# Issuing score and transposed-score matmuls of the first attention in pairs on TensorE

## The chip, the cores and the metric

The kernel runs on one core of one Trainium2 chip. The metric is the device time of one execution in microseconds (us); lower is better. Everything the kernel does is one program: five engines (TensorE, here PE; VectorE, DVE; ScalarE, ACT; GpSimd, POOL; and SyncE, SP, which issues DMAs) run their own instruction streams in order and meet at semaphores.

## The reference

A block of four residual layers on `x` of shape (8, 512, 128): attention "a" with 8 query heads and 2 key/value groups, a mixture of 8 experts with the two best taken per token, attention "b" with rotary positions, and the same mixture again. The change touches attention "a" alone:

```python
q = (x @ wq).reshape(Bq, Tq, N_KV, N_REP, HEAD_DIM)        # x is layer-normed
k = jnp.einsum('bkhl,ld->bkhd', (x @ wk_down).reshape(...), wk_up)
v = jnp.einsum('bkhl,ld->bkhd', (x @ wv_down).reshape(...), wv_up)
scores = jnp.einsum('bqhrd,bkhd->bhrqk', q, k) * scale
scores = jnp.where(causal, scores, jnp.finfo(scores.dtype).min)
probs = jax.nn.softmax(scores, axis=-1)
y = jnp.einsum('bhrqk,bkhd->bqhrd', probs, v)
return y.reshape(Bq, Tq, N_HEADS * HEAD_DIM) @ wo
```

## The kernel before

The program has five stages in a row: `attention_a`, the expert steps, `attention`, the expert steps again, and the combination. In `attention_a` the work is cut into 16 *quads*: one batch of 512 tokens and one key/value group, with four heads. A quad has ten *slots* (GROUPS = 10). A slot is one bank of scores of up to 512 columns: position j = 0 to 3 is the last query tile of head j against all keys, j = 4 to 7 two smaller tiles of one head, j = 8 and 9 one tile of two heads.

Each slot is worked twice on TensorE. `scores`, called S here, computes scores with queries on the partitions (line 421) and adds the causal mask by a second matmul of an identity with the mask (line 424); DVE reduces the bank to a row maximum (lines 669 to 676), in one or two instructions. When the ten maxima of a quad are there, TensorE turns them over (`max_t`), ACT copies them and a DMA puts them into the stacked queries. `scores_t`, called T here, then computes the same scores transposed, with the maximum already subtracted (line 437), and ACT takes the exponential into the probabilities (line 569); POOL clears the masked corner (line 817). S and T have two banks each: S of a slot waits until DVE has reduced the slot two before (`s_free`), T of a slot until ACT has taken the exponential of the slot two before (`st_free`).

Every engine walks the same hand-written list of steps, tau from -48 to 201. At step tau TensorE issues S of slot tau + 16 (LEAD = 16), then T of slot tau, then, where they are due, a piece of the values product and the bank rounds:

- `values`, called V0 to V5 here: the sums and the products of the probabilities with v, for a quad q at steps 10q + 11 to 10q + 16, one piece a step (line 455; weights of 128 rows by 32 columns).
- `bank_round`: the projections and other small products that share two banks, at fixed steps of each batch. For the steps of the text: `q0` at steps that are 6 modulo 20 and `q1` at 16 modulo 20 (line 476), `k` at 13 (line 480), `v` at 9 (line 483), `xt` at 0 (line 470), `fin` at 10 (line 492), `rt` at 1, `logit` at 3, `count` at 11, and `max_t` of each quad at 5 modulo 10.

ACT and DVE follow in the same steps. At step 6 (or 16) ACT takes the exponential of that step's slot, at step 16 it also normalises the next batch (`norm`, line 559, four instructions, which wait for DVE's Newton steps of step 15, and these wait for ACT's logarithm and exponential behind those of V3's sums), and then copies the q round (line 543). DVE at step tau first reduces the S of slot tau + 16, then does its other work of that step; at step 6 (or 16) that is the lower half of q, `q_lo` (line 640), which waits for ACT's copy. Only then comes step 7 (or 17) with the reduction of its own slot and then `yT` (line 693).

The stacked queries and keys reach SBUF by DMAs that SP issues from step 10q - 20 on; S of a position j below 4 waits for them by a semaphore of its own for each head. From step 144 on no S is left, and from step 160 on no T.

Of the kernel before, what the change touches and what calls it, by code (L numbers as in the profile page):

```python
# [16 lines left out]
P = 128  # L17
# [3 lines left out]
TPB = SEQ // P  # L21
# [33 lines left out]
def make_constants():  # L55

    c = {}
    c["ident"] = np.eye(P, dtype=np.float32)
    q, k = np.arange(P)[:, None], np.arange(P)[None, :]
    c["causal"] = np.where(k > q, np.float32(MASKED), np.float32(0)).astype(np.float32)  # L60
    c["before"] = (q < k).astype(np.float32)
    sel = np.zeros((HB, HB, P), np.float32)
    for h in range(HB):
        sel[h, h] = 1
    c["select"] = sel
    theta = np.exp((np.log(np.float32(ROPE_BASE)) * np.arange(DB // 2, dtype=np.float32)
                    / np.float32(DB)).astype(np.float64)).astype(np.float32)
    args = (theta[:, None] * np.arange(SEQ, dtype=np.float32)[None, :]).astype(np.float64)
    scale = DB ** -0.25
    c["rope_cos"] = np.tile(np.cos(args) * scale, (2 * HB, 1)).astype(np.float32)  # L70
    sin = np.sin(args) * scale
    c["rope_sin"] = np.tile(np.concatenate([-sin, sin]), (HB, 1)).astype(np.float32)
    c["rank_rev"] = np.tile(np.repeat(np.arange(E, 0, -1, dtype=np.float32), TPB), (P, 1))
    c["rank"] = np.tile(np.arange(E, 0, -1, dtype=np.float32), (P, TPB))
    c["region"] = np.tile(np.arange(E, dtype=np.float32) * REGION, (P, 1))
    carry = np.ones((E, TPB), np.float32)
    carry[:, 0] = 0
    c["carry"] = np.tile(carry.reshape(1, -1), (P, 1))
    c["step_no"] = np.repeat(np.arange(STEPS, dtype=np.float32), E)[None, :]
    t, p = np.arange(NT)[None, None, :], np.arange(P)[:, None, None]  # L80
    c["dest"] = (np.arange(2)[None, :, None] * TOKENS + t * P + p).astype(np.uint32).view(np.int32)
    pad = np.zeros((P, XROW), np.float32)
    pad[:, D] = np.full(P, NOWHERE, np.uint32).view(np.float32)
    c["pad"] = pad
    return c
# [7 lines left out]
def wait(eng, s, value):  # L93

    if not isinstance(value, int) or value > 0:
        eng.wait_ge(s, value)
# [15 lines left out]
def build(nc, io):  # L112
# [11 lines left out]
    with ctx:  # L124
# [87 lines left out]
        def attention_a():  # L212
# [3 lines left out]
            NQ = BATCH * G  # L216
            KS = 3 * DV
            KX = KS + 1
            GROUPS = 10
            LEAD = 16  # L220
# [19 lines left out]
            def quad_at(tau, offset):  # L240
                q, rest = divmod(tau - offset, GROUPS)
                return q if rest == 0 and 0 <= q < NQ else None
# [9 lines left out]
            def round_at(tau):  # L252
                return [(w, n) for t, w, n in rounds if t == tau]
# [5 lines left out]
            with on:  # L259
# [73 lines left out]
                def stack_count(h, q):  # L333

                    return 16 * (6 if h == 0 else 3) * (q + 1)
# [17 lines left out]
                causal, before = (prob_own[:, 3 * H * D + k * P:3 * H * D + (k + 1) * P] for k in range(2))  # L353
# [44 lines left out]
                def pe_program(pe):  # L398
# [5 lines left out]
                    def fold_values():  # L404
                        for h in range(H):
                            j, c = h % QUAD, h // QUAD
                            mm = pe.matmul(ps_z[DV * j:DV * j + DV, bass.ts(c, D)], wvu, wo_r[:, h, :], start=True, stop=True)
                        mm.then_inc(w_folded, 1)

                    def scores(q, j):  # L410
                        slot, out = GROUPS * q + j, ps_s[(GROUPS * q + j) % 2]
                        k = q % RING_S
                        if j < QUAD:
                            pe.wait_ge(stacked[j], stack_count(j, q))
                        if q == 0 and j == 0:
                            pe.wait_ge(masks_set, 1)
                        wait(pe, s_free, slot - 1)
                        tiles = ([(j, 3, 0)] if j < QUAD else [(j - QUAD, 2, 0), (j - QUAD, 0, 3 * P)] if j < 2 * QUAD else
                                 [(2 * (j - 2 * QUAD) + a, 1, 2 * P * a) for a in range(2)])
                        for h, qt, col in tiles:  # L420
                            pe.matmul(out[:, col:col + (qt + 1) * P], q_stack[0:KS, k, h, bass.ts(qt, P)],  # L421
                                      k_stack[0:KS, k, 0:(qt + 1) * P], start=True, stop=True)
                        for h, qt, col in tiles:
                            mm = pe.matmul(out[:, col + qt * P:col + (qt + 1) * P], ident_r[:], causal_r[:],
                                           start=False, stop=True, skip_group_check=True)
                        mm.then_inc(s_full, 1)

                    def scores_t(q, j):
                        slot, out = GROUPS * q + j, ps_st[(GROUPS * q + j) % 2]
                        k = q % RING_S  # L430
                        if j == 0:
                            pe.wait_ge(max_in, 16 * (q + 1))
                        wait(pe, st_free, slot - 1)
                        tiles = ([(j, 0, 0)] if j < QUAD else [(j - QUAD, 1, 0), (j - QUAD, 3, 3 * P)] if j < 2 * QUAD else
                                 [(2 * (j - 2 * QUAD) + a, 2, 2 * P * a) for a in range(2)])
                        for h, kt, col in tiles:
                            mm = pe.matmul(out[:, col:col + (TPB - kt) * P], k_stack[0:KX, k, bass.ts(kt, P)],
                                           q_stack[0:KX, k, h, kt * P:SEQ], start=True, stop=True)
                        mm.then_inc(st_full, 1)

                    def values(q, piece):

                        b, g = divmod(q, G)
                        sums, kts = ((True, (0,)), (False, (0,)), (True, (1,)), (True, (2, 3)), (False, (1,)), (False, (2, 3)))[piece]
                        out = ps_z if sums else ps_y
                        if piece == 0:
                            pe.wait_ge(masked, GROUPS * (q + 1))
                            pe.wait_ge(v_ready, b + 1)
                            if q == 0:
                                pe.wait_ge(w_ready, 2)  # L450
                            wait(pe, y_ready, q)
                        for kt in kts:
                            for h in range(QUAD):
                                left = ones[:] if sums else v[:, b % RING_V, kt * G + g, :]
                                mm = pe.matmul(out[h * DV:(h + 1) * DV, kt * P:SEQ], left, head_prob(q, h, kt),
                                               start=(kt == 0), stop=(kt == TPB - 1), skip_group_check=True)
                        if kts[-1] == TPB - 1:
                            mm.then_inc(z_full if sums else y_full, 1)
# [53 lines left out]
                        mm.then_inc(m_full, 1)  # L512

                    for tau in range(FIRST, LAST):
                        if 0 <= tau + LEAD < GROUPS * NQ:
                            scores(*divmod(tau + LEAD, GROUPS))
                        if 0 <= tau < GROUPS * NQ:
                            scores_t(*divmod(tau, GROUPS))
                        for piece in range(6):
                            q = quad_at(tau, 11 + piece)  # L520
                            if q is not None:
                                values(q, piece)
                        for w, n in round_at(tau):
                            bank_round(w, n)
                        if tau == FOLD:
                            fold_values()
# [1401 lines left out]
```

## Time and profile before

| | us |
|---|---|
| median of 3 runs (lowest to highest) | 1292.59 (1288.27 to 1296.24) |
| the profiled execution's own time | 1291.31 |
| its span, from the first to the last instruction | 1289.6 |
| steps 0 to 159 of the first attention | about 47.7 to 344.7 of the span |
| rest of the first attention and start of the experts | about 344.7 to 402 |
| mean granted TensorE clock over the span | 0.837 of full |

TensorE is busy for 79% of the whole span, DVE for 60%, ACT for 38% and POOL for 34%. The stages follow each other, so a microsecond more or less between 47.7 and 344.7 moves all that comes after. The granted clock stands at one of two levels, 1.2 and 2.4 GHz, written as 0.50 and 1.00 of full speed; a window that holds both shows a mean. In the rows below a matmul's duration is modelled and includes the way through the array, so the distance from one start to the next is the better measure of what it costs TensorE.

### The profile page before, as it was taken

How to read it: one execution, taken by the hardware profiler on the slowest of the kernel's cores; microseconds unless marked ns; L12 is line 12 of the kernel's file. 1: busy time of each engine (PE TensorE's matmuls, PEld its weight loads, DVE VectorE, ACT ScalarE, POOL GpSimd, SP SyncE). 2: the span in 40 equal slices, each digit the busy share in tenths (PEclk: the TensorE clock that was granted, in tenths of full speed). 3: DMA queues.
4: the chain of work that ended last, by engine and by line, in shares of the span. 5: the costliest groups of instructions: out<-in, count | busy, mean ns of one | idle time of the engine just before them, and what ended most of it. 6: DMA issues, size and time to landing. Idle time of an engine off the chain costs nothing. (4 is left out here: it accounts for less than half of the span.)

```text
span 1289.6 us, 22985 instructions
## 1 busy us (share of the span) xinstructions
PE 1016.7 (79%) x5984; PEld 747.7 (58%) x5985; DVE 770.2 (60%) x2286; ACT 483.8 (38%) x1071; POOL 434.3 (34%) x574
## 2 busy tenths in 40 slices
PE   5899999999734999999447887788773199999980
PEld 3655656556323888888324554454452088888870
DVE  4556866667362666666354657656665366666655
ACT  2455545545522555555102211222121055555540
POOL 0123445555561333333212233334433223333330
PEclk8788998889856999999767856777766599999995
DMA  5222232332211111111131213221120111111106
GB/s 152 75 73 66 72 85 77 83 83 73 69 34 38 45 43 43 40 42 45 52 80 40 57 51 82 71 76 33 51 65 19 42 38 43 41 43 42 41 23 195
DMA packets 82413, 78.17 MB, mean 61 GB/s; under 512 B 15295, under 2 KB 60106, under 8 KB 82344
## 3 DMA queue, kind: packets, MB, share of 16 engines
q1 hardware_dynamic: 69416, 58.38, 18.0%
q0 software_dynamic: 8704, 16.87, 4.0%
q10 hardware_dynamic: 4224, 2.10, 0.6%
q8 instruction: 31, 0.51, 0.2%
q14 instruction: 38, 0.31, 0.1%
HBM read 28.71 MB, written 21.18 MB: 39 GB/s over the span
## 5 line engine op out<-in xcount | busy, mean ns | idle before, releaser
L1799 POOL DMA_INDIRECT by_token<-sb_y_out,sb_to_row x144 | 141.4, 982 | 334.5 <-DVE sb_y_out L1791 303.4
L1748 PE MATMUL ps_ey<-sb_w_all,sb_h_hi 128*128 x576 | 144.1, 282 | 3.5 <-DVE sb_y_out L1791 3.5
L1749 PE MATMUL ps_ey<-sb_w_all,sb_h_lo 128*128 x576 | 144.1, 283 | 0.0
L1776 DVE TENSOR_TENSOR sb_h_lo<-ps_eh,sb_h_hi 128x512 fp32r<-128x512 f32 x144 | 99.6, 692 | 48.7 <-ACT sb_h_hi L1759 48.6
L1782 DVE SCALAR_TENSOR_TENSOR sb_h<-ps_eg,sb_up 128x512 f32<-128x512 f32 x144 | 99.6, 692 | 26.0 <-PE ps_eg L1740 9.3
L1748 PEld LDWEIGHTS ps_ey<-sb_w_all,sb_h_hi 128*128 128x128 f32 x576 | 108.8, 189 | 10.0 <-issue 4.4
L1749 PEld LDWEIGHTS ps_ey<-sb_w_all,sb_h_lo 128*128 128x128 f32 x576 | 109.1, 189 | 6.0
L1546 POOL DMA_INDIRECT gathered<-sb_rows_b,sb_at_row_b x64 | 63.6, 994 | 109.4 <-DVEq L1487 92.3
L1766 ACT COPY sb_y_low<-ps_ey 128x128 f32<-128x128 f32 x144 | 38.2, 265 | 161.8 <-PE ps_ey L1749 161.8
L1762 ACT COPY sb_up<-ps_eu 128x512 f32<-128x512 f32 x144 | 84.6, 588 | 18.3 <-PE ps_eu L1737 2.8
L1791 DVE TENSOR_TENSOR sb_y_out<-ps_ey,sb_y_low 128x128 f32<-128x128 f32 x144 | 42.0, 292 | 82.3 <-ACT sb_y_low L1766 82.3
L1759 ACT CAST sb_h_hi<-ps_eh 128x512 fp32r<-128x512 f32 x144 | 84.5, 587 | 17.3 <-PE ps_eh L1728 10.4
L1728 PE MATMUL ps_eh<-sb_ident,sb_h 128*128 128x128 f32 x576 | 87.9, 275 | 2.7 <-DVE sb_h L1782 2.7
L1722 PE MATMUL ps_ex<-sb_ident,sb_xg 128*128 128x128 f32 x144 | 41.9, 291 | 58.0 <-DMA sb_xg<-gathered 46.7
L843 POOL DMA_INDIRECT gathered<-sb_rows_a,sb_at_row_a x64 | 63.9, 999 | 17.9 <-issue 12.0
L1735 PE MATMUL ps_eu<-sb_w_all,sb_x_hi 128*128 x144 | 69.5, 483 | 0.0
L1772 DVE TENSOR_TENSOR sb_x_lo<-ps_ex,sb_x_hi 128x128 fp32r<-128x128 f32 x144 | 40.8, 284 | 41.5 <-ACT sb_x_hi L1756 41.0
L1728 PEld LDWEIGHTS ps_eh<-sb_ident,sb_h 128*128 128x128 f32 x576 | 61.3, 141 | 6.9 <-DVE sb_h L1782 4.9
L1756 ACT CAST sb_x_hi<-ps_ex 128x128 fp32r<-128x128 f32 x144 | 38.9, 270 | 70.2 <-PE ps_ex L1722 69.4
L817 POOL TENSOR_SCALAR_AFFINE_SELECT sb_prob_over_a<-sb_prob_over_a 128x256 f32<-128x256 f32 (+1 forms) x96 | 36.9, 384 | 79.9 <-ACT sb_prob_over_a L569 79.0
L421 PE MATMUL ps_s1a<-sb_k_stack_a,sb_q_stack_a 96*128 96x512 f32 (+3 forms) x128 | 48.6, 444 | 14.6 <-DVE sb_mx_a L669 13.5
L1722 PEld LDWEIGHTS ps_ex<-sb_ident,sb_xg 128*128 128x128 f32 x144 | 20.6, 143 | 65.6 <-DMA sb_xg<-gathered 48.1
(347 smaller groups left out, 2468.8 us busy)
## 6 DMA issues: line engine op xcount, KB each, us to landing
sb_xg<-gathered SPq DMA_DIRECT2D x144, 64.5 KB, 1.8
sb_q_stack_a<-sb_q_hi_a SPq DMA_DIRECT2D x128, 64.0 KB, 2.0
sb_w_raw_a<-in_w_ffn SPq DMA_DIRECT2D x19, 256.0 KB, 4.5
sb_q_stack_a<-sb_q_lo_a SPq DMA_DIRECT2D x64, 64.0 KB, 2.0
sb_parts_b<-by_token SPq DMA_DIRECT2D x16, 256.0 KB, 3.2
sb_q_stack_b<-sb_q_hi_b SPq DMA_DIRECT2D x32, 128.0 KB, 2.4
sb_q_stack_b<-sb_q_lo_b SPq DMA_DIRECT2D x32, 128.0 KB, 2.4
sb_parts_out<-by_token SPq DMA_DIRECT2D x16, 256.0 KB, 4.2
```

Source lines behind the costliest of these rows:

```text
L843: pool.indirect_dma_start(gathered, bass.IndirectOffsetOnAxis(ap=at_row[:, k, t:t + 1], axis=0), rows[:, r % 2, k, t, :], None).then_inc(r ...
L1546: pool.indirect_dma_start(gathered, bass.IndirectOffsetOnAxis(ap=at_row[:, k, h:h + 1], axis=0), rows[:, k, h, :], None).then_inc(rows_in, 16)
L1722: pe.transpose(ps_x[:, 0:P], xg[:, k, 0:D], ident[:]).then_inc(xt_full, 1)
L1728: mm = pe.transpose(ps_h[:, bass.ts(c, P)], h[:, k, bass.ts(c, P)], ident[:])
L1735: pe.matmul(ps_u[k][:], x_hi[:, k, :], u_hi, start=True, stop=False)
L1748: pe.matmul(ps_y[:, 0:2 * D], h_hi[:, k, cols], W_all[:, w_d], start=(c == 0), stop=False)
L1749: mm = pe.matmul(ps_y[:, 0:2 * D], h_lo[:, k, cols], W_all[:, w_d], start=False, stop=(c == FC - 1))
L1759: act.copy(h_hi[:, (u - 1) % 2, :], ps_h[:]).then_inc(hh_done, 1)
L1762: act.copy(up[:, u % 2, :], ps_u[u % 2][:]).then_inc(u_done, 1)
L1776: dve.tensor_tensor(h_lo[:, k, :], ps_h[:], h_hi[:, k, :].bitcast(F32), ALU.subtract).then_inc(hl_done, 1)
L1782: dve.scalar_tensor_tensor(out=h[:, k, :], in0=ps_g[k][:], scalar=0.0, in1=up[:, k, :], op0=ALU.max, op1=ALU.mult).then_inc(h_done, 1)
L1799: pool.indirect_dma_start(by_token, bass.IndirectOffsetOnAxis(ap=to_row[:, k:k + 1], axis=0), y[:, k, :], None, bounds_check=2 * TOKENS - ...
```

## The change

In each even step TensorE now issues S of two slots and then T of two slots; in odd steps it issues neither. Values pieces and bank rounds stay at their steps. So the order of two steps on TensorE, which was S, T, (V, rounds), S, T, (V, rounds), becomes S, S, T, T, (V, rounds of the even step), (V, rounds of the odd step). The other engines' lists are unchanged. A constant `causal_row` is added to the inputs; no instruction reads it.

```diff
+    c["causal_row"] = np.concatenate([np.zeros((P, (TPB - 1) * P), np.float32), c["causal"]], axis=1)
...
                     for tau in range(FIRST, LAST):
-                        if 0 <= tau + LEAD < GROUPS * NQ:
-                            scores(*divmod(tau + LEAD, GROUPS))
-                        if 0 <= tau < GROUPS * NQ:
-                            scores_t(*divmod(tau, GROUPS))
+                        if tau % 2 == 0:
+                            for slot in (tau, tau + 1):
+                                if 0 <= slot + LEAD < GROUPS * NQ:
+                                    scores(*divmod(slot + LEAD, GROUPS))
+                            for slot in (tau, tau + 1):
+                                if 0 <= slot < GROUPS * NQ:
+                                    scores_t(*divmod(slot, GROUPS))
                         for piece in range(6):
                             q = quad_at(tau, 11 + piece)
```

## Rows read from the trace of the kernel before

**Rows 1.** Busy time by engine in a stretch: us, PE, PEld, DVE, ACT, POOL, granted clock, DMA.

```profile
47.70:344.70 297.00, 276.81 (x2115) 174.60 (x2113) 190.57 (x537) 156.45 (x313) 138.63 (x252) 0.92 0.28 73
```

**Rows 2.** Waits of TensorE, 64 to 304 us: us in total, times, longest.

```profile
PE ps_s1a L421 <- DVE sb_mx_a L669: 12.1, 11, 1.9
...
PEld ps_za L455 <- issue: 5.5, 21, 0.4
PEld ps_s1a L421 <- issue: 5.2, 24, 0.2
```

**Rows 3.** Timeline around a q0 round: start us, duration us, engine, line [idle before].

```profile
134.30 1.13 PE L476 MATMUL ps_m0a<-sb_xT_a,sb_wq_a 128*128 128x512 f32 x2
...
135.54 0.59 ACT L543 CAST sb_q_hi_a<-ps_m0a 128x512 fp32r<-128x512 f32 x1 [1.32 <-PE ps_m0a L476]
...
135.84 0.45 PE L421 MATMUL ps_s0a<-sb_k_stack_a,sb_q_stack_a 96*128 96x384 f32 x2
...
136.15 0.69 DVE L640 TENSOR_TENSOR sb_q_lo_a<-ps_m0a,sb_q_hi_a 128x512 fp32r<-128x512 f32 x1
136.34 0.45 PE L437 MATMUL ps_st0a<-sb_q_stack_a,sb_k_stack_a 97*128 97x256 f32 x2
...
137.36 0.68 DVE L693 TENSOR_TENSOR sb_yT_a<-ps_ya,sb_z_fix_a 128x512 f32<-128x512 f32 x1
137.50 0.50 PE L421 MATMUL ps_s1a<-sb_k_stack_a,sb_q_stack_a 96*128 96x384 f32 x2 [0.70 <-DVE sb_mx_a L669]
...
139.17 0.48 PE L421 MATMUL ps_s0a<-sb_k_stack_a,sb_q_stack_a 96*128 96x384 f32 x2
...
139.71 0.45 PE L437 MATMUL ps_st0a<-sb_q_stack_a,sb_k_stack_a 97*128 97x512 f32 x1
140.00 1.95 PE L492 MATMUL ps_m0a<-sb_wo_a,sb_yT_a 128*128 128x128 f32 x16
...
142.25 0.45 PE L437 MATMUL ps_st1a<-sb_q_stack_a,sb_k_stack_a 97*128 97x512 f32 x1
...
142.63 1.06 PE L455 MATMUL ps_za<-sb_prob_a,sb_ones_a 128*32 128x512 f32 x8
```

**Rows 4.** Timeline from V3 to past the q1 round, the same columns.

```profile
109.20 0.64 PE L455 MATMUL ps_za<-sb_prob_over_a,sb_ones_a 128*32 128x256 f32 x8
...
109.65 0.40 PE L455 MATMUL ps_za<-sb_prob_a,sb_ones_a 128*32 128x128 f32 x8
...
109.98 0.50 PE L421 MATMUL ps_s1a<-sb_k_stack_a,sb_q_stack_a 96*128 96x512 f32 x1
110.12 0.60 ACT L574 ACTIVATE sb_z_fix_a<-ps_za 128x512 f32<-128x512 f32 x1 [0.22 <-PE ps_za L455]
...
110.76 0.85 PE L455 MATMUL ps_ya<-sb_prob_a,sb_v_a 128*32 128x384 f32 x8
...
113.88 1.65 ACT L559 ACTIVATE sb_xn_a<-sb_x,sb_ln_nmr_a,sb_ln_rstd_a 128x128 f32<-128x128 f32 x4 [0.53 <-DVE sb_ln_nmr_a L726]
...
115.43 0.56 ACT L543 CAST sb_q_hi_a<-ps_m1a 128x512 fp32r<-128x512 f32 x1
...
117.37 0.73 PE L421 MATMUL ps_s1a<-sb_k_stack_a,sb_q_stack_a 96*128 96x384 f32 x2 [1.44 <-DVE sb_mx_a L669]
...
118.86 0.63 PE L421 MATMUL ps_s0a<-sb_k_stack_a,sb_q_stack_a 96*128 96x384 f32 x2
...
120.25 1.05 PE L470 MATMUL ps_m0a<-sb_ident,sb_xn_a 128*128 128x128 f32 x4
...
122.62 1.88 PE L455 MATMUL ps_za<-sb_prob_over_a,sb_ones_a 128*32 128x512 f32 x8
```

**Rows 5.** Busy time and granted clock by stretches of 8 us, columns as in the first group.

```profile
116.00:124.00 8.00, 6.63 (x28) 4.83 (x28) 4.80 (x11) 5.35 (x11) 2.12 (x6) 0.59 0.18 44
124.00:132.00 8.00, 8.00 (x74) 4.68 (x70) 3.01 (x6) 3.37 (x6) 1.49 (x6) 0.98 0.46 117
132.00:140.00 8.00, 7.30 (x63) 5.51 (x56) 7.56 (x20) 4.63 (x11) 4.21 (x7) 1.00 0.14 40
```

## Prediction

> **What bounds the kernel now.** I read the stretch first. In steps 0 to 159 TensorE is busy for 276.8 of 297.0 us, DVE for 190.6 and ACT for 156.5 [rows 1]: TensorE sets the pace, and what counts is what it issues, where it stands still, and at which clock. So I read its waits next. The largest by far between 64 and 304 us is 12.1 us in 11 places, all at one instruction: S of an odd slot, held by a reduction on DVE [rows 2]. Then the timeline around them. They come once a quad, at S of position 5 (step 9 of each ten), which needs the reduction of position 3; DVE makes that one only after `q_lo`, which waits for ACT's copy of the q round. After a q0 round the gap is 0.70 us [rows 3], after a q1 round 1.44 us [rows 4], in the longest case 1.9 [rows 2]. Last the clock. Behind the q1 gap it falls to half: 116 to 124 us shows 0.59 and 124 to 132 shows 0.98, that is 2 x (0.41 + 0.02) x 8 = 6.9 us at 1.2 GHz; the stretch with the q0 gap stays at 1.00, and four others like it do [rows 5].
>
> **The change, part by part.** In every pair of steps the order S T V S T V becomes S S T T V V. No matmul is added or removed. What moves: the odd S and T go ahead of the even step's V and rounds; these come later by one S and one T; and the even T comes behind the odd S.
>
> *Fewer changes between S or T and V.* Pieces V1 and V2, and V3 and V4, become neighbours: 2 a quad, 32 in all. Each saves one change into the 32-column weights and one out. Into: T to V takes 142.63 - 142.25 = 0.38 us, T to a round with full-width weights 140.00 - 139.71 = 0.29, so 0.09 [rows 3]. Out: a 128-column piece takes 109.98 - 109.65 = 0.33 us up to the S behind it, while the 256-column piece ahead of it takes 0.45 to the next piece, so half of that, 0.225, would do: 0.105 [rows 4]. Together 0.195 x 32 = 6.2 us gained. The bounds are nothing and the whole idle time of weight loading at such places, 5.5/21 + 5.2/24 = 0.48 us each [rows 2], or 15.3; I take 6.2, since the distance of starts is what TensorE pays.
>
> The Trainium skill (TensorEngine Tiling (Array Packing), Key Properties) says that changing the tiling mode drains TensorE. The rows show such a drain, but most of it is time that a full-width neighbour costs as well; if each merged pair saved all of the 0.48 us, the sum below would be 9.1 us lower.
>
> *The q0 round.* Before: q0 (step 6), S3 T7 (step 7), S4 T8 (step 8), then S5. From the start of q0 to S5 takes 137.50 - 134.30 = 3.20 us, and the links are tight: copy on ACT from 135.54, `q_lo` from 136.15, the reduction, S5 [rows 3]. The change leaves these links as they are, but TensorE now issues S2 S3 T6 T7 V5 q0, then S4 S5 T8 T9. In the shadow of the 3.20 us lies S4 alone. S3 and T7 have moved ahead of q0, and T8 stands behind the waiting S5. A 512-column S and its T take 110.76 - 109.98 = 0.78 us including the change to V [rows 4], so 0.69 without; T8 takes 0.46 [rows 3]. TensorE reaches S5 1.15 us sooner after q0 and waits that much longer: the gap grows from 0.70 to about 1.85. Behind the wait are queued T8 and T9, for which ACT and then POOL wait; ACT has time to spare [rows 1]. Six such rounds (batches 2 to 7, steps 6 to 106): +6.9 us. If some other work filled the gap the cost would be nothing; there is none in the list.
>
> *The q1 round.* Here ACT's copy stands behind the normalisation (113.88, 1.65 us long), which hangs by DVE on ACT's work on V3's sums, begun at 110.12 [rows 4]. From the start of V3 to S5 takes 117.37 - 109.20 = 8.17 us. V3 belongs to an even step, so it now comes 0.78 us later (S and T of the odd slot go ahead of it), and T8 again stands behind S5: +0.78 + 0.46 = 1.24 us a round. Where DVE is behind for another reason, V3's delay is hidden and 0.46 is left. I take 1.2, six times: +7.2 us (bounds 2.8 and 7.4).
>
> *The clock behind q0.* A gap of 1.44 us was followed by half clock, one of 0.70 was not [rows 3 to 5]. At 1.85 us I expect the fall behind q0 as well, once a batch: six more stretches of 6.9 us. What one costs: an S and T take 120.25 - 118.86 = 1.39 us at half clock and 140.00 - 139.17 = 0.83 at full; V0 lasts 1.88 and 1.06 [rows 3, 4], so a factor of about 1.7. 6.9 us do the work of 4.06, a loss of 2.84. From it I take 0.4, since at full clock the next two S would have to wait for DVE, which has `yT` and two reductions ahead of them (137.36 on) [rows 3]. 2.4 x 6 = +14.4 us. Bounds: nothing (no fall) and half of 6.9 each, 20.7.
>
> The Trainium skill (TensorE: Matmul & The Clock Gate, Terms) prices throttled time at its length times the share of pulses that is lost, so half of 6.9, or 3.45 us a fall. The rows show less, because S and T are not all streaming; by its price the sum would be 6.3 us higher.
>
> *The rest.* In steps -16 to -1 the q rounds of batch 1 meet S alone: about +1 us, between 0 and 2. The stacked queries are wanted one step sooner for odd positions; among the waits of TensorE's matmuls between 64 and 304 us there is no DMA, so nothing there. SP, which waits for T before it refills a ring place, and `max_t` at odd steps see S and T no later than before. POOL's masks follow ACT, and V0 stands eleven steps behind its quad's first T: nothing. From 344.7 us on POOL's sends set the time, and they move with the rest.
>
> Sum against the profiled execution's own time: 1291.3 - 6.2 + 6.9 + 7.2 + 14.4 + 1.0 = 1314.6 us. That execution lies 1.3 us under the median of the three runs, well within their spread of 8 us, so I give 1314 for the median. A change of under 1% (13 us) is about what cannot be told from none here.
>
> **The rivals.** *A, the forecast (0.55):* both gaps grow and the clock falls behind q0 as well; its own range runs from 1304 to 1322. *B (0.20):* the gaps grow, but the clock does not fall behind q0. For it speaks that S4 splits the gap, S4 itself waiting a little for its own reduction, so that TensorE is never idle for 1.4 us at a stretch; against it, that the 1.85 us of idle time stand within 2.4 us. Time: 1314.6 - 14.4 = 1300. *C, faster (0.10):* the changes of weight width decide. Place: the 32 merged pairs of V; price: up to 15.3 us; it decides if S5 no longer hangs on q0, that is if its chain is done within the 1.35 us that q0 and S4 take. That leaves 1291.3 - 15.3 = 1276; with only part of it, 1276 to 1287. For it: the idle time of weight loading ahead of V [rows 2]. Against it: the 3.20 us of links, two of them waits that the trace names [rows 3]. This is the way the rule of the Trainium skill on tiling modes (TensorEngine Tiling (Array Packing), Key Properties) points. *D (0.08):* longer gaps keep the clock low past 6.9 us behind q1 too: another 6 x 2.4, so 1329. *E (0.07):* the new order is taken up by slack between the engines and only the small gain stays: 1285 to 1293, no change.
>
> **How the numbers follow.** The likeliest is A, 1314. The range leaves out C and most of D: low end 1294, from B with the lower price of q1 (1300 - 4.4 = 1296) and a little of the drains' gain; high end 1325, from A with the clock at its upper bound (+6.3), the start-up at 2 and some of D. Slower by over 1% (above 1305.5) are A nearly whole, D, and a tenth of B: 0.63. Within 1%: the rest of B, E, and part of A and C: 0.30. Faster (under 1279.7): the lower part of C, 0.07.
>
> **What would show it.** In the timeline after: S S T T V V; S of position 5 waiting some 1.8 us behind q0 (a part of it ahead of S of position 4) and 2.6 us behind q1; about 12 falls of the clock between 64 and 304 us in place of six, a mean clock of about 0.84 there in place of 0.91; the last T some 20 us later; the stages behind unchanged in length. I am wrong if the gap behind q0 stays near 0.7 us (then some link of its chain was not what held S5), if the clock stays up behind it (then B), or if a stretch without q rounds becomes shorter by more than 0.4 us a quad (then the drains are worth more than the distance of starts).

## Result and the profile after

The changed kernel takes 1320.82 us in the median of four runs (1317.82 to 1323.08), the kernel before 1294.31 beside it (four runs, 1288.27 to 1296.24). The ratio is 1.0232 with a 95% interval of 1.0196 to 1.0269: slower by 2.3%, 7 us above the forecast and within its range. Here and below, medians and ranges are over all runs, and a ratio compares the runs that lie within 1.5% of the fastest of their kernel. The profiled execution took 1317.82 us with a span of 1316.1, which is 26.5 us more than the one before. Its T of step 0 starts at 51.39 us (before 47.78) and its last T ends at 373.80 (344.65): 3.6 us of the loss lie ahead of the loop, 25.5 in it, and behind it the rest is 2.6 us shorter (942.3 against 944.95).

The loop by windows (columns as in [rows 1]); the first two lines answer to [rows 1], the others to [rows 5]:

```profile
51.39:373.80 322.41, 291.31 (x2109) 195.61 (x2109) 185.99 (x533) 152.67 (x313) 138.43 (x253) 0.86 0.26 67
64.00:330.00 266.00, 242.57 (x1713) 163.86 (x1712) 155.19 (x442) 124.28 (x255) 110.00 (x201) 0.84 0.27 71
...
188.00:196.00 8.00, 6.39 (x49) 5.18 (x48) 6.55 (x19) 4.34 (x11) 2.17 (x5) 0.93 0.01 3
196.00:204.00 8.00, 8.00 (x54) 6.85 (x54) 3.00 (x12) 1.39 (x3) 2.28 (x5) 0.65 0.43 105
204.00:212.00 8.00, 7.96 (x66) 4.06 (x65) 7.06 (x29) 4.38 (x10) 1.99 (x4) 1.00 0.21 61
212.00:220.00 8.00, 5.81 (x39) 4.15 (x40) 5.83 (x14) 6.13 (x14) 7.12 (x10) 0.92 0.09 30
220.00:228.00 8.00, 8.00 (x47) 4.51 (x46) 2.40 (x6) 3.51 (x7) 5.90 (x12) 0.65 0.50 130
```

One batch now shows two falls of the clock: behind q0 (196 to 204 us at 0.65) and behind q1 (220 to 228). From T0 to the last T TensorE stood 31.1 us without a matmul and 92.2 us at half clock (added up over windows of half a microsecond); before it was 20.2 and 47.8.

Its waits from 48 to 330 us, matmuls and then weight loads (us in total, times, longest), against [rows 2]:

```profile
PE ps_s1a L422 <- DVE sb_mx_a L673: 23.4, 14, 2.2
...
PEld ps_s0a L422 <- DVE sb_mx_a L673: 9.2, 12, 1.9
```

Over the same 48 to 330 us the first wait came to 12.3 us in 12 places in the kernel before, so it is the same wait, nearly doubled. There is also a second one that the matmuls' own view hides: the weights of S of position 4 wait as well, while the modelled end of the q round still counts TensorE as busy.

The timeline around a q0 round, against [rows 3]:

```profile
190.13 1.12 PE L477 MATMUL ps_m1a<-sb_xT_a,sb_wq_a 128*128 128x512 f32 x2
...
190.83 0.67 PE L422 MATMUL ps_s0a<-sb_k_stack_a,sb_q_stack_a 96*128 96x384 f32 x2
...
191.37 0.59 ACT L547 CAST sb_q_hi_a<-ps_m1a 128x512 fp32r<-128x512 f32 x1 [1.61 <-PE ps_m1a L477]
...
191.99 0.69 DVE L644 TENSOR_TENSOR sb_q_lo_a<-ps_m1a,sb_q_hi_a 128x512 fp32r<-128x512 f32 x1 [0.89 <-ACT sb_q_hi_a L547]
...
192.59 0.68 DVE L673 TENSOR_REDUCE sb_mx_a<-ps_s1a 128x1 f32<-128x512 f32 x1
...
193.33 0.50 PE L422 MATMUL ps_s1a<-sb_k_stack_a,sb_q_stack_a 96*128 96x384 f32 x2 [1.61 <-DVE sb_mx_a L673]
...
193.89 0.46 PE L438 MATMUL ps_st0a<-sb_q_stack_a,sb_k_stack_a 97*128 97x256 f32 x2
...
194.19 0.40 PE L438 MATMUL ps_st1a<-sb_q_stack_a,sb_k_stack_a 97*128 97x256 f32 x2
...
194.42 1.42 PE L484 MATMUL ps_m0a<-sb_wv_a,sb_xT_a 128*128 128x64 f32 x8
```

From q0 to S5 it is 193.33 - 190.13 = 3.20 us, as before to the hundredth: the chain of copy, `q_lo` and reduction has not moved. In between TensorE has S4 alone, so the gap is 1.61 us in place of 0.70, and T8 and T9 stand behind it.

The timeline from V3 past the q1 round, against [rows 4]:

```profile
208.89 0.64 PE L456 MATMUL ps_za<-sb_prob_over_a,sb_ones_a 128*32 128x256 f32 x8
...
209.81 0.60 ACT L578 ACTIVATE sb_z_fix_a<-ps_za 128x512 f32<-128x512 f32 x1 [0.51 <-PE ps_za L456]
...
213.26 1.12 PE L477 MATMUL ps_m1a<-sb_xT_a,sb_wq_a 128*128 128x512 f32 x2
...
213.75 1.65 ACT L563 ACTIVATE sb_xn_a<-sb_x,sb_ln_nmr_a,sb_ln_rstd_a 128x128 f32<-128x128 f32 x4 [1.17 <-DVE sb_ln_nmr_a L730]
...
217.25 0.51 PE L422 MATMUL ps_s1a<-sb_k_stack_a,sb_q_stack_a 96*128 96x384 f32 x2 [2.15 <-DVE sb_mx_a L673]
```

From V3 to S5 it is 8.36 us (8.17 in [rows 4]); the gap is 2.15 us.

**Where the time went.** I cut both loops at the q rounds and read each stretch by windows. Stretches from a q0 round to the next q1 round, two of six and the sum of all, in the kernel before:

```profile
134.30:153.56 19.26, 18.56 (x163) 11.97 (x159) 16.93 (x57) 9.47 (x19) 7.81 (x16) 1.00 0.28 70
174.99:194.44 19.45, 18.76 (x163) 12.05 (x159) 15.87 (x56) 9.47 (x19) 6.86 (x14) 1.00 0.28 70
...
sum 114.35, PE 110.65 PEld 70.24 DVE 88.42 ACT 57.15 POOL 42.87; mean PE 18.44 PEld 11.71 DVE 14.74 ACT 9.52 POOL 7.14
```

The same stretches in the changed kernel, by the same windows:

```profile
190.13:213.26 23.13, 21.43 (x162) 15.26 (x158) 16.10 (x59) 9.15 (x19) 6.75 (x14) 0.85 0.23 59
234.66:257.80 23.14, 21.69 (x163) 15.19 (x159) 16.51 (x60) 9.15 (x19) 6.80 (x14) 0.85 0.23 58
...
sum 138.00, PE 127.62 PEld 88.49 DVE 88.78 ACT 55.02 POOL 43.22; mean PE 21.27 PEld 14.75 DVE 14.80 ACT 9.17 POOL 7.20
```

They grew by 23.65 us, 3.9 each in the mean (2.8 to 5.8), and in four of the six the clock went from 1.00 to 0.85. The first had some half clock already (0.92, now 0.84); the third holds a longer fall, of 10.2 us (0.80). The five stretches from a q1 round to the next q0 round, whose clock had fallen already, one and the sum of all, in the kernel before:

```profile
153.56:174.99 21.43, 19.57 (x139) 12.43 (x135) 11.21 (x28) 12.16 (x25) 13.14 (x23) 0.84 0.35 94
...
sum 105.39, PE 96.53 PEld 60.86 DVE 55.59 ACT 58.90 POOL 53.38; mean PE 19.31 PEld 12.17 DVE 11.12 ACT 11.78 POOL 10.68
```

and in the changed kernel:

```profile
213.26:234.66 21.40, 19.25 (x138) 12.53 (x135) 10.45 (x22) 12.08 (x25) 15.03 (x25) 0.84 0.30 81
...
sum 104.05, PE 93.09 PEld 60.22 DVE 51.98 ACT 58.16 POOL 52.83; mean PE 18.62 PEld 12.04 DVE 10.40 ACT 11.63 POOL 10.57
```

These did not grow at all (-1.3 us). The piece ahead of the first q0 gave +0.2 and the one behind the last q1 +3.1 (its own gap grew from 0.34 to 1.62 us, and it holds 3.4 us more of half clock); together 25.5. So nearly all of the loss sits behind the six q0 rounds.

### The profile page after: what moved, and what is told of

It is laid out like the page before. It is cut to its first block and busy times, and to the rows that moved or that the text cites. A ratio compares the mean times of both kernels' runs of the same rounds, so it can differ in the third digit from the quotient of the medians.

```text
span 1316.1 us, 22985 instructions
## 1 busy us (share of the span) xinstructions
PE 1029.2 (78%) x5984; PEld 768.4 (58%) x5985; DVE 766.8 (58%) x2286; ACT 480.0 (36%) x1071; POOL 434.1 (33%) x574
## 5 line engine op out<-in xcount | busy, mean ns | idle before, releaser
L1786 DVE SCALAR_TENSOR_TENSOR sb_h<-ps_eg,sb_up 128x512 f32<-128x512 f32 x144 | 99.6, 692 | 25.8 <-PE ps_eg L1744 9.2
L422 PE MATMUL ps_s1a<-sb_k_stack_a,sb_q_stack_a 96*128 96x512 f32 (+3 forms) x128 | 43.9, 411 | 27.1 <-DVE sb_mx_a L673 24.6
```

The costliest lines, as they stand in the source:

```text
L1786: dve.scalar_tensor_tensor(out=h[:, k, :], in0=ps_g[k][:], scalar=0.0, in1=up[:, k, :], op0=ALU.max, op1=ALU.mult).then_inc(h_done, 1)
```

## Experiments

The kernel before was timed again beside each experiment; over all its runs it lay between 1280 and 1303 us (but for one of 2346, left out of the ratio), so ratios count, not single times. Four points were open: whether the q rounds are the cause, whether the gap or the clock behind it costs the time, whether the drains are worth anything, and what the start-up does.

**1 and 2. Half the change each.** Pairs only at steps 0, 2, 4 of each ten (away from the q rounds), and only at 6 and 8 (around them).

```diff
-                        if tau % 2 == 0:
+                        paired = tau % GROUPS < 6      # experiment 2: >= 6
+                        if not paired:
+                            ...
+                        elif tau % 2 == 0:
```

> The changed kernel, but S and T are paired only in steps 0, 2 and 4 of each ten; steps 6 to 9, around the q rounds, have the old order. My theory: the cost sits at the q rounds (less TensorE work in the shadow of a chain that did not move, and half clock behind it), so it is gone except for V3's delay ahead of q1: before 1294.3, less the drains 6.2, plus up to 6 x 0.78 for q1: 1294 us (1290 to 1298), the gap behind q0 back at 0.7 us with full clock. Rival: pairs cost everywhere, since two S in a row and two T in a row each wait for DVE or ACT; three of five pairs are left, so 3/5 of the 26.5 us: 1310.

> The other part alone: S and T are paired only in steps 6 and 8 of each ten, the steps around the q rounds. My theory: nearly the whole cost without the drains' gain: 1294.3 + 6.9 (q0) + 14.4 (clock behind q0) + 2.8 (T8 behind q1) + 1 = 1319 us, with a gap of 1.6 to 1.9 us and half clock behind every q0. Rival, pairs cost everywhere: two of five pairs, 1305.

Pairs away from the q rounds: 1309.43 us (12 runs, 1293.71 to 1317.97), ratio 1.0096 (1.0056 to 1.0137). Pairs around them: 1310.34 us (4 runs), ratio 1.0133 (1.0078 to 1.0189). Both missed. By the ratios the two halves add up to the whole (0.96 + 1.33 = 2.29%), but only some four sevenths of it belong to the pairs around the q rounds; each ratio has about 0.5% to either side. The rival, that pairs cost wherever they stand, gave 1310 and 1305 us, so it is not refuted by the first. In the first the gaps behind q0 were back at 0.61 to 0.71 us in five of the six rounds (1.08 in one); what costs its 1% is not shown, since its runs spread over 24 us and the one that was profiled is a long one (1314.06 us). That one has 73.9 us of half clock in the loop, against 47.8 in the kernel before, and one of its falls, of 3.4 us, begins at about 181 us behind a wait that the kernel before does not have there, of S of position 7 for the second half of a reduction:

```profile
180.51 0.50 PE L422 MATMUL ps_s1a<-sb_k_stack_a,sb_q_stack_a 96*128 96x384 f32 x2 [0.85 <-DVE sb_mx_a L683]
```

The second experiment gives the cleanest price of a fall. Four like stretches from q0 to q1, in one execution, all with a gap of 1.61 or 1.62 us:

```profile
145.63:168.95 23.32, 21.70 (x162) 15.14 (x158) 16.94 (x59) 9.37 (x19) 7.35 (x14) 0.85 0.23 58
190.42:213.73 23.31, 21.70 (x163) 15.13 (x159) 15.61 (x56) 9.37 (x19) 7.20 (x14) 0.85 0.23 58
235.16:255.27 20.11, 18.50 (x162) 11.98 (x158) 16.86 (x59) 9.32 (x19) 7.28 (x14) 1.00 0.26 66
276.56:296.67 20.11, 18.50 (x162) 11.99 (x158) 14.45 (x48) 9.31 (x19) 7.22 (x14) 1.00 0.26 68
```

The same work takes 3.20 us more with the fall. The last two lines against the same rounds of the kernel before (19.25 and 19.47) are the price of the gap alone: 0.86 and 0.64 us.

**3. The gap filled.** The changed kernel, with the score matmuls of position 4 issued six times in quads 2 to 13 (redundant work into the same bank): S5 waits for the same chain, but TensorE has hardly any idle time ahead of it.

```diff
-                        for h, qt, col in tiles:
+                        for h, qt, col in tiles * (6 if j == QUAD and 2 <= q < 14 else 1):
```

> The changed kernel with filler: in the 12 quads that follow a q round, the score matmuls of position 4 are issued six times in place of once (the same values into the same bank), some 1.5 us of TensorE work between the q round and the S that waits. The chain of copy, q_lo and reduction does not change, so S of position 5 starts when it did; only TensorE is not idle meanwhile. My theory, with the clock as the largest term: the falls behind q0 go (6 x 2.4) and those behind q1 too if 1.5 of 2.15 us filled is enough: 1306 us with the first alone, 1292 with both. Rival: the gaps themselves carry the loss and the clock follows without costing: 1321 or more, since the filler frees nothing.

1295.0 us (10 runs), ratio 1.003 (0.9993 to 1.0067): 25.8 us less than the change, with more work. A q0 round of it, on TensorE:

```profile
175.14 1.13 PE L477 MATMUL ps_m1a<-sb_xT_a,sb_wq_a 128*128 128x512 f32 x2
175.70 2.23 PE L422 MATMUL ps_s0a<-sb_k_stack_a,sb_q_stack_a 96*128 96x384 f32 x12
...
178.34 0.51 PE L422 MATMUL ps_s1a<-sb_k_stack_a,sb_q_stack_a 96*128 96x384 f32 x2 [0.18 <-DVE sb_mx_a L673]
```

and that stretch by windows:

```profile
175.14:195.22 20.08, 19.82 (x172) 13.66 (x168) 15.87 (x58) 9.11 (x19) 6.72 (x14) 1.00 0.27 68
```

S5 comes 3.20 us behind q0, exactly as in the changed kernel, so nothing was done to the chain; but the clock stays at 1.00 and the stretch takes 20.08 us in place of 23.13. The clock is the largest term, the gap itself the smaller one. Not all of the 25.8 us undoes the change, though: the filler also stands behind the q1 rounds, where it takes away falls that the kernel before has too (experiment 5).

**4. T ahead of S in the pair** (T T S S), to put T8 and T9 back into the shadow of q0.

```diff
+                            for slot in (tau, tau + 1):
+                                ... scores_t ...
                             for slot in (tau, tau + 1):
-                                ... scores_t ...
+                                ... scores ...
```

> The changed kernel with the order in the pair turned round: T T S S in place of S S T T. T8 and T9 then stand ahead of S of position 5 instead of behind it, and fill 0.92 us of the gap. My theory: the gap behind q0 goes from 1.6 to about 0.9 us, the clock holds behind q0 (less 14.4), q1's gap from 2.15 to 1.2: 1320.8 - 14.4 - 6 x 0.9 - 6 x 0.9 = 1296 us or, where the clock still falls in part, up to 1305. Rival, the cost is in two S in a row for DVE: as the changed kernel, 1321.

1317.93 us (6 runs), ratio 1.0229 (1.0176 to 1.0282): a miss. The wait only changed hands. Behind its q0 round, on TensorE and then on ACT:

```profile
181.71 1.13 PE L477 MATMUL ps_m1a<-sb_xT_a,sb_wq_a 128*128 128x512 f32 x2
182.27 0.80 PE L438 MATMUL ps_st0a<-sb_q_stack_a,sb_k_stack_a 97*128 97x256 f32 x2
184.54 0.51 PE L438 MATMUL ps_st1a<-sb_q_stack_a,sb_k_stack_a 97*128 97x256 f32 x2 [1.47 <-ACT sb_prob_a L573]
...
182.95 0.58 ACT L547 CAST sb_q_hi_a<-ps_m1a 128x512 fp32r<-128x512 f32 x1 [2.60 <-PE ps_m1a L477]
183.43 0.57 ACT L609 CAST sb_neg_max_a<-ps_m0a 4x512 fp32r<-4x512 f32 x1
183.91 0.58 ACT L573 ACTIVATE sb_prob_a<-ps_st1a 128x512 f32<-128x512 f32 x1
```

T9 needs the bank whose exponential stands on ACT behind the copy of q and of the maxima. Both kinds of bank are tied to the q round, through DVE for S and through ACT for T; only work of slots 7 and 8 that needs neither could cover it, and the alternating order had kept that there.

**5. The same filler in the kernel before** (five times, in the odd quads 3 to 13, whose gap follows q1).

```diff
-                        for h, qt, col in tiles:
+                        for h, qt, col in tiles * (5 if j == QUAD and 3 <= q < 14 and q % 2 == 1 else 1):
```

> The kernel before, with filler in the six quads behind a q1 round: the score matmuls of position 4 are issued five times in place of once (same values, same bank), some 1.2 us of TensorE work in a gap of 1.4 to 1.9. The chain to S of position 5 is untouched, so it starts when it did. Theory: only the falls of the clock behind q1 go, 6 x 3.2 us by what a fall costs between like stretches of one execution in the earlier runs: 1294 - 19 = 1275 us. Rival, the clock is paid for mostly in gaps that are there anyway: 1290 or more.

1282.61 us (10 runs), ratio 0.9925 (0.9886 to 0.9963), half clock in the loop down from 47.8 to 23.9 us. It is faster by adding work; less than expected, since some falls remain. Experiment 3 is 1.1% above it (1.0030 over 0.9925). Some 4 us of that is the gap behind q0, which is filled there and not gone (20.08 us a stretch against 19.3 to 19.5); the rest is not placed.

**6 and 7. The chain itself.** DVE's `q_lo` moved behind the reduction of the next step, from batch 2 on, in the kernel before and in the changed one.

```diff
+                        for w, n in round_at(tau - 1):
+                            if w in ("q0", "q1") and n >= 2:
+                                bank_take(w, n)
...
-                            bank_take(w, n)
+                            if w not in ("q0", "q1") or n < 2:
+                                bank_take(w, n)
```

> The kernel before, with one thing moved on DVE: from batch 2 on, the lower half of q (q_lo) is made behind the reduction of the next step instead of ahead of it. S of position 5 then no longer hangs on q_lo. Theory: the gaps behind q0 and q1 (12 us in all) shrink to some tenths and the falls behind q1 go with them (19 us): 1294 - 12 - 19 = 1263 us, up to 1272 if T9 now waits behind ACT's copy and some gap and some falls stay. Rival, another wait takes its place in full (ACT's normalisation holds the exponentials and so T): 1290 to 1294.

> The changed kernel with the same move on DVE. Theory: the pairing costs only by the chain through q_lo, so with that chain gone the pairs keep their drains' gain and lose nothing else: 6 us under the kernel before with this move, 1257 us, or up to 1275 where the next reductions (position 4) hold S of position 6 for 0.5 us. Rival, S S T T costs by itself: 13 to 26 us above the kernel before with this move.

The kernel before became 1285.29 us (10 runs), ratio 0.9938 (0.9899 to 0.9978), the changed one 1288.29 (10 runs), ratio 0.9973 (0.9930 to 1.0016). So one edit on DVE takes 32.5 us off the changed kernel and some 7 us off the other: with S5 no longer behind `q_lo`, the order on TensorE costs 0.4% (1.0035, some 0.6% to either side) in place of 2.3%. Both missed in size, as another wait comes next. In the kernel before, behind a q1 round:

```profile
149.66 0.40 PE L421 MATMUL ps_s1a<-sb_k_stack_a,sb_q_stack_a 96*128 96x384 f32 x2
...
151.33 0.50 PE L437 MATMUL ps_st1a<-sb_q_stack_a,sb_k_stack_a 97*128 97x256 f32 x2 [1.04 <-ACT sb_prob_over_a L569]
```

S5 follows at once, and T9 waits for ACT instead, 1.04 us.

**8 and 11. The drains by themselves.** The kernel before, one S and one T a step, with the pieces of V as neighbours (steps 11, 12, 12, 14, 14, 16); and the same with the filler of experiment 5.

```diff
-                        for piece in range(6):
-                            q = quad_at(tau, 11 + piece)
+                        for piece, at in enumerate((11, 12, 12, 14, 14, 16)):
+                            q = quad_at(tau, at)
```

> The kernel before with the values pieces V1 and V2 both at the first one's step and V3 and V4 likewise, so that two pieces stand side by side as in the changed kernel, while S and T stay one and one: the drains alone. Theory: 32 changes of weight width less, 0.195 us each: 1294 - 6 = 1288 us, where no fall of the clock is gained or lost. Upper price by the idle time of weight loading: 1279. Rival, the drains are worth nothing: 1294.

> The kernel before with V1 V2 and V3 V4 side by side and the filler behind q1, as against the kernel before with that filler alone (1282.6): the drains with the clock held where it fell. Theory: 6 us less, 1277. Rival, the drains are worth nothing: 1282 or more.

1296.91 us (12 runs), ratio 1.0043 (1.0007 to 1.0079), and with the filler 1288.77 us (10 runs), ratio 1.0013 (0.9969 to 1.0057) where the filler alone had 0.9925. Both missed. Where no fall stands in the way the saving is there; two stretches of experiment 8 from q0 to q1, with the gap of 0.70 us as before:

```profile
177.73:196.83 19.10, 18.39 (x162) 12.25 (x158) 16.33 (x57) 9.47 (x19) 6.65 (x14) 1.00 0.28 71
218.38:237.27 18.89, 18.18 (x162) 12.17 (x158) 16.56 (x57) 9.47 (x19) 7.07 (x15) 1.00 0.28 71
```

Against the same rounds of the kernel before (19.45 and 19.25) that is 0.35 and 0.36 us for two merged pairs, 0.18 a pair. But half clock in the loop rose from 47.8 to 64.9 us in experiment 8, and from 23.9 (filler alone) to 34.1 in 11. In experiment 8 the gap behind q1 is 1.86 us in five of the six rounds, where it was 1.42 to 1.86.

**9 and 10. All together.** Late `q_lo`, merged V and a filler of four in the kernel before; late `q_lo` and the same filler in the changed one. The edits are those above.

> The kernel before with all three: q_lo behind the next reduction, V1 V2 and V3 V4 side by side, and filler (position 4's score matmuls four times in place of once) in the six quads behind a q1 round. Theory, terms that add: 1285.3 with the move alone, less 6 for the drains, less about 10 for three falls of the clock that the move left behind q1: 1270 us. Rival: the three remove the same idle time, and the best of them is the bound: 1282 to 1285.

> The changed kernel with q_lo behind the next reduction and the same filler behind q1. It differs from the run with all three in S and T alone: two and two here, one and one there; both have the values pieces side by side. Theory: pairs cost nothing but by the q_lo chain, so 1270 to 1275, within 5 us of that run. Rival, pairs cost by themselves: 10 us or more above it.

1277.41 us (10 runs), ratio 0.9929 (0.9893 to 0.9965), and 1293.7 us (10 runs), ratio 1.0049 (1.0018 to 1.0080). The first has the lowest median of all, though no better a ratio than experiments 5 and 6 alone, which fits the rival, that they remove the same idle time. The second is 16 us above it and not within 5. A stretch from q0 to q1 without a fall, by windows, in experiment 9:

```profile
168.32:186.87 18.55, 18.23 (x163) 12.27 (x159) 15.93 (x57) 9.36 (x19) 6.68 (x14) 1.00 0.28 73
```

and one in experiment 10:

```profile
172.62:192.21 19.59, 18.88 (x162) 12.34 (x159) 16.51 (x59) 9.16 (x19) 6.69 (x14) 1.00 0.27 69
```

Like stretches without a fall are 0.7 to 1.0 us longer in experiment 10. Of the 1.04 us here, 0.4 shows as idle time, in waits of S and T for the two banks, which a pair asks for at once; the rest lies within the modelled busy time. Another part lies ahead of the loop. The T of step 0, in experiment 9 and then in 10:

```profile
45.99 0.45 PE L437 MATMUL ps_st0a<-sb_q_stack_a,sb_k_stack_a 97*128 97x512 f32 x1
...
50.81 0.73 PE L438 MATMUL ps_st0a<-sb_q_stack_a,sb_k_stack_a 97*128 97x512 f32 x1
```

The two profiled executions are 9.0 us apart (spans of 1281.8, the longest run of experiment 9, and 1290.8): 4.8 ahead of T0, 6.5 in the loop, with 43.8 us of half clock against 34.1, and -2.3 behind it. How the 16 us of the medians divide is open. So here the pairs cost 1.2% with the `q_lo` link gone (1.0049 over 0.9929), more than between experiments 6 and 7.

**12. The start-up.** Pairs only from step 0 on.

```diff
-                        if tau % 2 == 0:
+                        paired = tau >= 0
+                        if not paired:
+                            ...
+                        elif tau % 2 == 0:
```

> The changed kernel with the pairs only from step 0 on, so that the first groups enter one at a time as in the kernel before. Theory (the start-up costs 3.6 us because two groups of scores must be reduced by DVE before the first transposed ones): the first T starts at 48 us in place of 51.4, the loop stays at about 322 us, 1318 us in all against 1321 for the change, ratio about 1.020. Rival (the first steps are bound by the loads and the later start is made up inside the loop): no change against the change, 1321 us, ratio 1.023, the last T ends at 374 us as in the changed kernel.

1320.62 us (4 runs), ratio 1.0243 (1.0197 to 1.0288), the same as the change. Its loop:

```profile
48.52:371.51 322.99, 291.15 (x2110) 195.95 (x2109) 185.27 (x534) 152.62 (x313) 138.94 (x253) 0.86 0.26 67
```

T0 came 2.9 us earlier, as the theory said, and the last T 2.3 us earlier, against the rival; yet the span is 1315.8 against 1316.1, since what follows the loop took 2.0 us more. T0 also differs between executions: it lies at 46.0 to 48.9 us in the seven profiled kernels that issue one S at a time ahead of step 0, and at 48.7 to 51.4 in the five that pair every S there. So the later start is real, some 2.5 us in the mean; whether any of it reaches the end, four runs of each cannot tell.

## Why the prediction was right, and which of its steps were not

**What bounds the kernel.** Confirmed by experiments 6 and 7: S5 is held by `q_lo`, and taking that link away undoes most of the loss in the changed kernel. Experiments 9 and 10 say that it is not all: without the link the pairs still cost 1.2%.

**The clock behind q0, the largest term: mechanism right, size low.** Half clock in the six stretches rose from 3.0 us, in the first alone, to 44.4 (five falls of 6.8 and one of 10.2), that is by as much as six falls of 6.9, as forecast; the mean clock between 64 and 330 us is 0.84, as forecast. What failed is the price of one fall: a fall of 6.8 us cost 3.20 us in experiment 2, not 2.4, so the term is 6 x 3.2 = 19 us in place of 14.4. The two steps to the 2.4 took off too much: the factor of 1.7, read from two kinds of matmul, gives 2.84, while 3.20 out of 6.8 us is a factor of 1.9, and that leaves no room for the 0.4 us taken off because the next S would have to wait for DVE anyway. The size of the gap, from which I took that the clock would fall, does not settle it either: in experiment 2 two of the four late rounds had the same gap and no fall. The Trainium skill (TensorE: Matmul & The Clock Gate, Terms) prices throttled time at its length times the share of pulses lost, an estimate of 3.45 us here; the trace agrees to within a tenth, better than with my factor and allowance. Rival B is refuted by the windows behind q0, and experiment 3 shows that the fall, and not the wait, was most of the price.

**The q0 round: right.** The gap is 1.61 us in place of 0.70, forecast 1.85; over six rounds +5.9 us (forecast +6.9). The difference is T8, which I charged at its modelled duration, 0.46 us. In the changed kernel's timeline the next instruction follows T8 after 0.30 us and T9 after 0.23: distances of starts are the price, as I had argued for the drains and not held to here.

**The q1 round: the term that failed.** I gave +7.2 us (bounds 2.8 and 7.4). The gaps grew by 3.7 us over six rounds (2.15 in five and 1.62 in the last, against 1.42, 1.44, 1.86, 1.85, 1.73 and 0.34), and the stretches behind them, from q1 to q0, by nothing (-1.3 us over five). Two things take the difference: merged V gives back 0.36 us a stretch, and one of the five had half as long a fall. Adding them (1.8 us, and 3.4 us of half clock at 3.2/6.9 = 1.6 us) leaves 2.1 us over five rounds, 0.4 each, close to the 0.46 of my lower bound. From V3 to S5 it took 8.2 to 8.6 us in these five rounds, but 8.2 to 9.0 before. I had read the term from one round, of 8.17 us; in three of the five the chain had been held up longer already (8.49 to 8.97), so that a later V3 was hidden there, at least in part, which is the case of the lower bound. Part of TensorE's waiting also went ahead of S4, which starts 0.95 to 1.32 us behind q1, where the S behind it had started after 0.56; the round's modelled end covers that, so it was not visible as a gap. That this waiting costs so little because the fall behind it slows everything anyway is my reading; no run isolates it.

**The drains: right in size, not in worth.** Forecast -6.2 us for 32 pairs at 0.195; experiment 8 measured 0.18. End to end experiments 8 and 11 show no gain, and the loop has more half clock; that TensorE only reaches its waits sooner is my reading. The Trainium skill's rule that a change of tiling mode drains TensorE (TensorEngine Tiling (Array Packing), Key Properties) is in keeping with the 0.18 us, but rival C, built on it, has nothing for it in these runs.

**The start-up.** T0 is 3.6 us later and not 1, outside my bound of 2 (2.5 in the mean of all profiled kernels); experiment 12 shows that the later start comes from the pairs ahead of step 0; whether it reaches the end is open.

**The sum.** By stretches, as the terms were forecast and as they came: behind the q0 rounds +19.0 (6.9 + 14.4, less six times two drains of 0.195) and +23.65; behind five q1 rounds +4.1 and -1.3; behind the last q1 round -0.8 and +3.1; ahead of T0 +1 and +3.6; behind the last T nothing and -2.6. The errors are -4.6, +5.4, -3.9, -2.6 and +2.6 (and 0.2 ahead of the first q0), which leaves the sum 3 us short of the profiled execution. It came out near by luck, because they cancel, above all the clock put too low against q1 put too high. Of the last stretch I had not asked what the end of the S work does; there S5's gap, T's waits for ACT (1.9 us in place of 0.7) and half a fall came together.

**The rivals and what stays open.** A holds, at its upper end. B and C are answered above; D has nothing for it, since the clock behind q1 is 0.84 in both kernels; E would have needed the growth behind q0 to be taken up, and it is not. What the account does not explain is experiment 1: by it pairs away from the q rounds should have gained a little, and they cost 1%. The growth of half clock in experiment 8, which merges V as they do, and the wait of S of position 7 in its own profile are the nearest hints. Together with the 1.2% between experiments 9 and 10 it leaves a rival that the prediction does not have: pairs cost about 1% by themselves, besides the chain through `q_lo`. The 0.4% between experiments 6 and 7, with 0.6% to either side, does not settle it.

## What to carry to other kernels

On an engine that works in order, ask of each instruction what it covers: matmuls moved ahead of the producer of a chain no longer hide that chain, and those put behind the waiting instruction do not either, though none was added. Then ask what the gap does to the clock, since here 0.9 us of idle time brought 3.2 us with it, and in the changed kernel redundant matmuls in the gaps took off 25.8 us and one DVE instruction moved behind another 32.5, where the order of the matmuls had cost 26.5. Measure a saving end to end as well as in its place: 0.18 us a pair was there at full clock, and nothing of it at the end.

## What the runs showed of the hardware

A fall of the clock mostly lasted 6.8 us; some lasted 3.4 and a few 10.2. Equal gaps were not always followed by one: in experiment 2 gaps of 1.61 us behind q0 were followed by half clock at 190 us and not at 235. Nor did a fall need a long gap: in the kernel before the last q1 round has gaps of 0.34 and 0.24 us alone, and half clock from about 281 us on. The same program differs from run to run by up to 22 us (the kernel before from 1280 to 1303), and its mean granted clock with it: 0.844 in the shortest run, 0.823 in the longest but the one left out. And a kernel can become faster by doing more: the filler of experiment 5 adds matmuls that write the same values again, and saves 0.75%.
